# Holding W and most of x back behind an indirect gather, and spreading preparing passes and turns

## Chip, core and metric

One core of a Trainium2 chip runs the whole kernel. The metric is device time in microseconds (us). TensorE (PE) multiplies, VectorE (DVE), ScalarE (ACT) and GpSimd (POOL) work on tiles, SyncE (SP) issues most DMA transfers, ScalarE and GpSimd issue a few. Each engine runs its own program in the order in which it is written; semaphores tie the engines together.

## What is computed

```python
# x (64, 32, 512), codebook (64,), tokens (64,), weight (512, 512), scale_log, lora_A (64, 512), lora_B (512, 64)
delta = lora_B @ lora_A * (32 / 64)
cb = codebook / clip(max|codebook|, 1e-8)
scale = exp(scale_log)                           # one per row and group of 128 columns
normalized = (weight + delta) / scale
idx = searchsorted((cb[:-1] + cb[1:]) * 0.5, normalized, side='left')
w = (cb[idx] - normalized) + normalized
w_eff = w * scale + delta
x = x + x @ w_eff.T
x = x + einsum('bct,bcd->bdt', x, experts[tokens])   # experts (16, 32, 32): one matrix for each of 64 batches
```

## The kernel before

The output is computed as one product of two prepared operands. The first is z, x with each batch's 32 x 32 expert matrix (plus the identity, for the residual) applied; the second is M, the transpose of w_eff plus the identity. Both are kept in two parts of a lower-precision type, `z_hi` and `z_lo`, `m_hi` and `m_lo`, and a product is the sum of three.

- **Loads.** SyncE loads the tokens (`tok_sb`) and the scales, waits for the tokens, and issues eight transfers of x (`load_x`, two row tiles or 512 KB each) and four of W (`load_w`, 256 KB each) in a written order. ScalarE loads the codebook and both LoRA factors. GpSimd issues one indirect gather: row `tokens[p]` of the experts for each partition into `pick`. Later SyncE stores the output tiles.
- **Picked rows.** When `pick` has landed, GpSimd adds 1 to the diagonal (the "raise", L240), VectorE transposes (`turned_pick`, L519), and VectorE, ScalarE and GpSimd copy the four 32-row parts into the block-diagonal `blocks`.
- **z.** For each of 8 pairs of row tiles TensorE does 16 matmuls of x with `blocks` (`make_z`, L380). ScalarE makes `z_hi` from it (L319), TensorE subtracts `z_hi` again (`less_high`, L387), ScalarE makes `z_lo` (L324). Three pairs of PSUM banks rotate.
- **M.** W has four tiles of 128 rows, u = 0 to 3. VectorE makes `wg` = W + delta (`add_lora`, L545), `norm` = wg / scale (`normalize`, L550), `fixed` = wg + delta (`make_fixed`, L557, in the place of wg), and then `quantize`: eight steps over the codebook's thresholds, each a jump (L570) and an add (L584), and last `eff` (L591). GpSimd adds the identity into `fixed`. TensorE turns `eff` into one PSUM bank (`turn`, L398), ScalarE copies it to `m_hi` (`high_m`, L337), VectorE makes `m_lo` from the rest (`low_m`, L561).
- **Products.** For each u four products of 512 columns, n = 0 to 15, of 12 matmuls each: m_hi with z_lo, m_hi with z_hi, m_lo with z_hi, four each (`accumulate`, L407). ScalarE copies each result out (L342) and SyncE stores it. The last product is done in two halves.

The order of all this is written by hand, engine by engine. `turn(0)` stands after the eighth `make_z`; the other turns stand ahead of each fourth product.

Of the kernel before, what the change touches and what calls it, by code (L numbers as in the profile page):

```python
# [29 lines left out]
NB = 4  # L30
N_OUT = OC * NB
WARM_UP = 10

N_BANKS = 8
TURN_BANK = 0
# [7 lines left out]
def build(nc, x, codebook, tokens, weight, scale_log, lora_a, lora_bt, experts, out):  # L43
# [3 lines left out]
    with ExitStack() as ctx:  # L47
# [51 lines left out]
        delta = sb("delta", [P, OC, T])  # L99
        wg = sb("wg", [P, OC, T])  # L100
        norm = sb("norm", [P, OC, T])
        fixed = wg
        jump = sb("jump", [P, 3, T])
        acc = sb("acc", [P, T])
        eff = sb("eff", [P, 2, T])
# [31 lines left out]
        wg_ready = [sem(f"wg_ready{u}") for u in range(OC)]  # L137
        normed = [sem(f"normed{u}") for u in range(OC)]
        fixed_made = sem("fixed_made")
        fixed_ready = sem("fixed_ready")  # L140
        eff_ready = sem("eff_ready")
        turned = sem("turned")
# [39 lines left out]
        @block.sync  # L182
        def _(sp):
            sp.dma_start(tok_sb[:], tokens.rearrange("(p o) -> p o", o=1)).then_inc(tok_in, 16)
            sp.dma_start(slog[:], scale_log).then_inc(slog_in, 16)

            def load_x(i):
                sp.dma_start(x_sb[:, 2 * i:2 * i + 2], x_rows[:, 2 * i:2 * i + 2]).then_inc(x_in[i], 16)

            def load_w(u):  # L190
                sp.dma_start(w_sb[:, u], weight[u * P:(u + 1) * P]).then_inc(w_in[u], 16)

            sp.wait_ge(tok_in, 16)
            load_x(0)
            load_w(0)
            load_x(1)
            load_x(2)
            load_w(1)
            load_x(3)
            load_x(4)  # L200
            load_w(2)
            load_w(3)
            load_x(5)
            load_x(6)
            load_x(7)

            for n in range(N_OUT - 1):
                u, b = n // NB, n % NB
                sp.wait_ge(out_copied, n + 1)
                sp.dma_start(out[u * P:(u + 1) * P, b * T:(b + 1) * T], out_sb[:, n]).then_inc(stored, 16)  # L210
            for half in range(2):
                sp.wait_ge(last_copied, half + 1)
                at = (NB - 1) * T + half * HN
                sp.dma_start(out[(OC - 1) * P:OC * P, at:at + HN],
                             out_sb[:, N_OUT - 1, half * HN:(half + 1) * HN]).then_inc(stored, 16)
            sp.wait_ge(stored, 16 * (N_OUT + 1))

        @block.gpsimd
        def _(pool):
            done = [0]  # L220

            def run(ins):
                done[0] += 1
                ins.then_inc(pool_step, 1)
                return done[0]

            def need(n):
                pool.wait_ge(pool_step, n)

            need(run(nc.gpsimd.memset(ident[:], 0.0)))  # L230
            nc.gpsimd.affine_select(out=ident[:], in_=ident[:], compare_op=ALU.not_equal, fill=1.0, base=0,  # L231
                                    pattern=[[-1, P]], channel_multiplier=1).then_inc(ident_ready, 1)
            nc.gpsimd.memset(blocks[:], 0.0).then_inc(blocks_clear, 1)
# [41 lines left out]
                                            ).then_inc(search_step, 1)  # L275
                pool.wait_ge(search_step, searched[0])

            def add_identity(u):
                pool.wait_ge(fixed_made, u + 1)
                own = fixed[:, u, u * P:(u + 1) * P]  # L280
                need(run(nc.gpsimd.tensor_tensor(own, own, ident[:], ALU.add)))  # L281

            pool.wait_ge(levels_counted, 1)
            used_levels = pool.value_load(count_i[0:1, 0:1], min_val=1, max_val=L)
            add_identity(0)
            with pool.If(used_levels > SLOTS + 1):
                search_all(0)
            pool.sem_inc(fixed_ready, 1)
            for u in range(1, OC):
                add_identity(u)  # L290
            with pool.If(used_levels > SLOTS + 1):
                for u in range(1, OC):
                    search_all(u)
            pool.sem_inc(fixed_ready, OC - 1)

        @block.scalar
        def _(act):
            act.dma_start(cb_raw[:], codebook.rearrange("(o l) -> o l", o=1).broadcast_to([P, L])
                          ).then_inc(cb_in, 16)
            act.dma_start(lbt_sb[:], lora_bt).then_inc(lora_b_in, 16)  # L300
            act.dma_start(la_sb[:], lora_a).then_inc(lora_a_in, 16)

            act.wait_ge(ident_ready, 1)
            nc.scalar.activation(warm_sb[:], ident[:, 0:1], ACT.Copy).then_inc(warm, 1)
            nc.scalar.activation(minus_ident[:], ident[:], ACT.Copy, scale=-1.0).then_inc(minus_ready, 1)

            for u in range(OC):
                act.wait_ge(lora_ready, u + 1)
                nc.scalar.activation(delta[:, u], ps[:, LORA_BANKS[u]], ACT.Copy, scale=LORA_SCALE  # L309
                                     ).then_inc(delta_ready, 1)  # L310

            act.wait_ge(blocks_clear, 1)
            act.wait_ge(pick_turned, 1)  # L313
            for q in (2, 3):
                nc.scalar.activation(own_block(q), turned_block(q), ACT.Copy).then_inc(blocks_ready, 1)  # L315

            def high_z(p):
                act.wait_ge(z_ready, p + 1)
                nc.scalar.activation(pair(z_hi, p), ps[:, z_banks(p)].rearrange("t s (g n) -> t s g n", g=G), ACT.Copy  # L319
                                     ).then_inc(z_hi_ready, 1)  # L320

            def low_z(p):
                act.wait_ge(z_less_hi, p + 1)
                nc.scalar.activation(pair(z_lo, p), ps[:, z_banks(p)].rearrange("t s (g n) -> t s g n", g=G), ACT.Copy  # L324
                                     ).then_inc(z_lo_ready, 1)

            def normalize(u):
                act.wait_ge(scaled, 1)
                act.wait_ge(wg_ready[u], 1)
                for g in range(G):  # L330
                    group = slice(g * P, (g + 1) * P)
                    last = nc.scalar.activation(norm[:, u, group], wg[:, u, group], ACT.Copy, scale=rscale[:, u, g:g + 1])
                last.then_inc(normed[u], 1)

            def high_m(u):
                act.wait_ge(turned, u + 1)
                nc.scalar.activation(m_hi[:, u].rearrange("p (g o) -> p g o", g=G), turn_bank, ACT.Copy  # L337
                                     ).then_inc(m_hi_ready, 1)

            def copy_out(n):  # L340
                act.wait_ge(out_ready, n + 1)
                nc.scalar.activation(out_sb[:, n], out_bank(n), ACT.Copy).then_inc(out_copied, 1)  # L342

            for p in range(PAIRS):
                high_z(p)
                if p > 0:
                    low_z(p - 1)
            high_m(0)
            low_z(PAIRS - 1)
            for n in range(N_OUT - 1):  # L350
                copy_out(n)
                if n % NB == 2 and n // NB + 1 < OC:
                    high_m(n // NB + 1)
            for half in range(2):
                act.wait_ge(out_ready, N_OUT + half)
                nc.scalar.activation(out_sb[:, N_OUT - 1, half * HN:(half + 1) * HN], ps[:, LAST_BANKS[half], 0:HN],  # L356
                                     ACT.Copy).then_inc(last_copied, 1)

        @block.tensor
        def _(pe):  # L360
# [37 lines left out]
                    last = nc.tensor.transpose(turn_bank[:, g, :], eff[:, u % 2, g * P:(g + 1) * P], ident[:])  # L398
                last.then_inc(turned, 1)

            def accumulate(dst, u, n_cols):
                k = 0
                for mm, zz in ((m_hi, z_lo), (m_hi, z_hi), (m_lo, z_hi)):
                    if mm is m_lo:
                        pe.wait_ge(m_lo_ready, u + 1)
                    for g in range(G):
                        last = nc.tensor.matmul(dst, mm[:, u, g * P:(g + 1) * P], zz[:, g, n_cols],  # L407
                                                start=(k == 0), stop=(k == 3 * G - 1))
                        k += 1
                last.then_inc(out_ready, 1)  # L410

            def product(n):
# [6 lines left out]
                    pe.wait_ge(z_lo_ready, PAIRS)  # L419
                if n >= len(OUT_BANKS):  # L420
                    pe.wait_ge(out_copied, n - len(OUT_BANKS) + 1)
                accumulate(out_bank(n), u, slice(b * T, (b + 1) * T))

            pe.wait_ge(lora_b_in, 16)
            pe.wait_ge(lora_a_in, 16)
# [3 lines left out]
            for p in range(PAIRS):  # L429
                make_z(p)  # L430
                if p > 0:
                    less_high(p - 1)
            turn(0)
            less_high(PAIRS - 1)
            for n in range(N_OUT - 1):
                product(n)
                if n % NB == 2 and n // NB + 1 < OC:
                    turn(n // NB + 1)
            for half in range(2):
                at = (NB - 1) * T + half * HN  # L440
                accumulate(ps[:, LAST_BANKS[half], 0:HN], OC - 1, slice(at, at + HN))
# [2 lines left out]
        def _(dve):  # L444
# [108 lines left out]

            def make_fixed(u):

                dve.wait_ge(normed[u], 1)
                V.tensor_tensor(fixed[:, u], wg[:, u], delta[:, u], ALU.add).then_inc(fixed_made, 1)  # L557

            def low_m(u):
                dve.wait_ge(m_hi_ready, u + 1)  # L560
# [34 lines left out]
            normalize(0)  # L595
            need(slots_known)
            quantize(0, {1: lambda: make_fixed(0)})
            for u in range(1, OC):
                add_lora(u)
            for u in range(1, OC):  # L600
                normalize(u)
            for u in range(1, OC):
                make_fixed(u)
            quantize(1, {3: lambda: low_m(0)})
            quantize(2, {3: lambda: low_m(1)})
            quantize(3, {3: lambda: low_m(2)})
            low_m(3)


# [26 lines left out]
```

## Time and profile before

| | us |
|---|---|
| median of 3 runs | 88.3 (87.78 to 89.1) |
| profiled execution | 88.85 |
| span of its instructions | 87.0 |
| TensorE busy | 74.4 (86%) |
| VectorE busy | 59.3 (68%) |
| ScalarE busy | 33.4 (38%) |
| GpSimd busy | 8.3 (10%) |

The span runs from the first to the last instruction of the profiled execution; all times of the trace count from its start. Matmuls are pipelined and their ends are modelled, so the starts of TensorE's rows are the safer figures. The mean granted clock of TensorE was 0.939 of full speed. Of the two names with PE, PE is the matmul and PEld the weight load that runs beside it.

### The profile page before, as it was taken

The numbers are of one execution on the slowest core, as the hardware profiler recorded it, in microseconds if no ns is written. First come the engines' busy times: TensorE is split into PE (matmuls) and PEld (weight loads), VectorE is DVE, ScalarE is ACT, GpSimd is POOL, SyncE is SP. The second block draws the span as 40 slices with busy tenths as digits, with TensorE's granted clock in tenths as the row PEclk, the third lists the DMA queues.
The fourth block names the chain that finished last, engine by engine and source line by source line (L and its number), as shares of the span: only waits on it lengthen the run. The fifth ranks groups of instructions, "written<-read, shape, count | busy, mean of one in ns | idle before, by whom it ended". The sixth has DMA issues, their size and how long they took to land.

```text
span 87.0 us, 1128 instructions
## 1 busy us (share of the span) xinstructions
PE 74.4 (86%) x392; PEld 63.1 (73%) x392; DVE 59.3 (68%) x163; ACT 33.4 (38%) x46; POOL 8.3 (10%) x14
## 2 busy tenths in 40 slices
PE   3999200399999999959999999999999999999970
PEld 3964000399999999928888888888888888888960
DVE  0089409999999999999999999999998020000000
ACT  0706404504488888892222222205220242022230
POOL 6540014000300002800000000000000000000000
PEclk9999965555999999999999999999999999999998
DMA  0468999996000000000023302333033312331141
GB/s 1 136 244 253 345 388 405 385 385 253 0 0 0 8 0 0 0 4 0 9 111 128 121 26 94 121 121 119 2 121 121 121 42 86 121 121 50 71 181 60
DMA packets 5941, 10.33 MB, mean 119 GB/s; under 512 B 944, under 2 KB 1200, under 8 KB 5936
## 3 DMA queue, kind: packets, MB, share of 16 engines
q1 hardware_dynamic: 5488, 9.45, 29.8%
q0 software_dynamic: 144, 0.52, 1.7%
q10 hardware_dynamic: 304, 0.30, 1.1%
q8 instruction: 3, 0.05, 0.2%
q14 instruction: 2, 0.02, 0.1%
HBM read 6.07 MB, written 4.19 MB: 118 GB/s over the span
## 4 chain that ended last, share of the span: by engine, by line
PE 75%; DMA 13%; ACT 6%; DVE 1%; issue 1%; POOL 0%; ACTq 0%
PE ps L407 51%; PE ps L380 19%; DMA pick<-in_experts,tok_sb 9%; DMA tok_sb<-in_tokens 4%; PE ps L387 3%; ACT blocks L315 2%; PE ps L398 2%; DVE turned_pick L519 1%; ACT z_hi L319 1%; ACT z_lo L324 1%; ACT m_hi L337 1%; ACT x_sb L356 0%; POOL pick L240 0%; ACTq L313 0%
## 5 line engine op out<-in xcount | busy, mean ns | idle before, releaser
L380 PE MATMUL ps<-blocks,x_sb 128*128 128x128 f32 x128 | 17.9, 302 | 7.3 <-ACT blocks L315 7.3
L380 PEld LDWEIGHTS ps<-blocks,x_sb 128*128 128x128 f32 x128 | 17.7, 218 | 8.7 <-issue 8.1
L342 ACT ACTIVATE x_sb<-ps 128x512 f32<-128x512 f32 x15 | 9.0, 599 | 31.8 <-PE ps L407 31.8
L584 DVE TENSOR_TENSOR acc<-acc,jump 128x512 f32<-128x512 f32 x28 | 19.1, 682 | 0.1
L407 PE MATMUL ps<-z_lo,m_hi 128*128 128x512 f32 (+1 forms) x68 | 17.8, 383 | 0.7 <-ACT m_hi L337 0.7
L570 DVE TENSOR_SCALAR jump<-norm,top,top_step 128x512 f32<-128x512 f32 x32 | 17.3, 552 | 0.1
L407 PE MATMUL ps<-z_hi,m_hi 128*128 128x512 f32 (+1 forms) x68 | 17.4, 377 | 0.0
L407 PE MATMUL ps<-z_hi,m_lo 128*128 128x512 f32 (+1 forms) x68 | 17.3, 377 | 0.0
L407 PEld LDWEIGHTS ps<-z_lo,m_hi 128*128 128x128 f32 x68 | 12.1, 188 | 3.3 <-ACT m_hi L337 1.1
L407 PEld LDWEIGHTS ps<-z_hi,m_hi 128*128 128x128 f32 x68 | 12.4, 188 | 2.4
L407 PEld LDWEIGHTS ps<-z_hi,m_lo 128*128 128x128 f32 x68 | 12.4, 188 | 2.3
L319 ACT ACTIVATE z_hi<-ps 128x1024 fp32r<-128x1024 f32 x8 | 8.2, 1026 | 7.4 <-PE ps L380 7.4
L324 ACT ACTIVATE z_lo<-ps 128x1024 fp32r<-128x1024 f32 x8 | 8.2, 1022 | 0.0
L387 PE MATMUL ps<-z_hi,minus_ident 128*128 128x512 f32 x16 | 5.7, 439 | 0.2 <-ACT z_hi L319 0.2
L561 DVE TENSOR_TENSOR m_lo<-ps,m_hi 128x512 fp32r<-128x512 f32 x4 | 2.7, 683 | 3.9 <-ACT m_hi L337 3.9
L363 PE MATMUL ps<-ident 128*128 128x128 f32 x20 | 4.0, 382 | 1.5 <-POOL ident L231 1.5
L281 POOL TENSOR_TENSOR wg<-wg,ident 128x128 f32<-128x128 f32 x4 | 3.3, 828 | 18.2 <-DVE wg L557 18.1
L591 DVE SCALAR_TENSOR_TENSOR eff<-acc,scale,wg 128x128 f32<-128x128 f32 x16 | 4.6, 346 | 0.5
L363 PEld LDWEIGHTS ps<-ident 128*128 128x128 f32 x20 | 3.8, 292 | 1.5 <-POOL ident L231 1.5
L315 ACT ACTIVATE blocks<-turned_pick 32x512 f32<-32x512 f32 x2 | 2.1, 1063 | 4.3 <-DVE turned_pick L519 4.3
L366 PE MATMUL ps<-la_sb,lbt_sb 64*128 64x512 f32 x8 | 3.7, 598 | 0.1
L309 ACT ACTIVATE delta<-ps 128x512 f32<-128x512 f32 x4 | 2.4, 597 | 3.5 <-PE ps L366 3.5
(64 smaller groups left out, 42.9 us busy)
## 6 DMA issues: line engine op xcount, KB each, us to landing
x_sb<-in_x SPq DMA_DIRECT2D x8, 512.0 KB, 9.2
out<-x_sb SPq DMA_DIRECT2D x15, 256.0 KB, 2.5
w_sb<-in_weight SPq DMA_DIRECT2D x4, 256.0 KB, 8.8
out<-x_sb SPq DMA_DIRECT2D x2, 128.0 KB, 1.9
lbt_sb<-in_lora_bt ACTq DMA_DIRECT2D x1, 128.0 KB, 4.0
la_sb<-in_lora_a ACTq DMA_DIRECT2D x1, 128.0 KB, 3.7
cb_raw<-in_codebook ACTq DMA_DIRECT2D x1, 32.0 KB, 3.6
tok_sb<-in_tokens SPq DMA_DIRECT2D x1, 0.5 KB, 3.1
```

Of the source, the lines that this page charges most:

```text
L315: nc.scalar.activation(own_block(q), turned_block(q), ACT.Copy).then_inc(blocks_ready, 1)
L319: nc.scalar.activation(pair(z_hi, p), ps[:, z_banks(p)].rearrange("t s (g n) -> t s g n", g=G), ACT.Copy).then_inc(z_hi_ready, 1)
L324: nc.scalar.activation(pair(z_lo, p), ps[:, z_banks(p)].rearrange("t s (g n) -> t s g n", g=G), ACT.Copy).then_inc(z_lo_ready, 1)
L342: nc.scalar.activation(out_sb[:, n], out_bank(n), ACT.Copy).then_inc(out_copied, 1)
L363: nc.tensor.matmul(ps[:, FIRST_Z_BANK, 0:P], ident[:], ident[:], start=True, stop=True)
L366: nc.tensor.matmul(ps[:, LORA_BANKS[u]], lbt_sb[:, u * P:(u + 1) * P], la_sb[:], start=True, stop=True).then_inc(lora_ready, 1)
L380: last = nc.tensor.matmul(z_bank(r)[:, g], x_sb[:, r, g * P:(g + 1) * P], blocks[:, r], start=(g == 0), stop=False, skip_group_check=True)
L387: last = nc.tensor.matmul(z_bank(r), minus_ident[:], z_hi[:, :, r * P:(r + 1) * P], start=False, stop=True, skip_group_check=True)
L407: last = nc.tensor.matmul(dst, mm[:, u, g * P:(g + 1) * P], zz[:, g, n_cols], start=(k == 0), stop=(k == 3 * G - 1))
L570: return run(V.tensor_scalar(jump[:, s % 3], norm[:, u], top[:, s:s + 1], top_step[:, s:s + 1], ALU.is_gt, ALU.mult))
L584: a = run(V.tensor_tensor(acc[:], acc[:], jump[:, s % 3], ALU.add))
L591: V.scalar_tensor_tensor(eff[:, u % 2, group], acc[:, group], scale[:, u, g:g + 1], fixed[:, u, group], ALU.mult, ALU.add).then_inc(eff_re ...
```

## The change

SyncE waits for the gather (`pick_in`) after the first transfer of x; W and the other seven transfers of x follow. `fixed` has a tile of its own and is made from delta and W in one fused instruction, so it waits for no norm. On VectorE tile 1 has its own add, norm and fixed row ahead of it; those of tiles 2 and 3 go into the steps of the tile before, and their norms to ScalarE, between copies out. `low_m` stands at other steps. `turn(0)` and `high_m(0)` go between the seventh and eighth pair of z; the other turns go into the fourth product of each u, ahead of its m_lo matmuls. GpSimd has the choice of the rare path (over nine used levels) once, around all four tiles.

```diff
@@ build
+TURN0_AFTER = 6
...
-        fixed = wg
+        fixed = sb("fixed", [P, OC, T])
...
             sp.wait_ge(tok_in, 16)
             load_x(0)
+            sp.wait_ge(pick_in, 16)
             load_w(0)
             load_x(1)
             load_x(2)
@@ gpsimd
-            add_identity(0)
             with pool.If(used_levels > SLOTS + 1):
-                search_all(0)
-            pool.sem_inc(fixed_ready, 1)
-            for u in range(1, OC):
-                add_identity(u)
-            with pool.If(used_levels > SLOTS + 1):
-                for u in range(1, OC):
+                for u in range(OC):
+                    complete(u)
                     search_all(u)
-            pool.sem_inc(fixed_ready, OC - 1)
+                    pool.sem_inc(fixed_ready, 1)
+            with pool.If(used_levels <= SLOTS + 1):
+                for u in range(OC):
+                    complete(u)
+                    pool.sem_inc(fixed_ready, 1)
@@ scalar
                 if p > 0:
                     low_z(p - 1)
-            high_m(0)
+                if p == TURN0_AFTER:
+                    high_m(0)
             low_z(PAIRS - 1)
             for n in range(N_OUT - 1):
+                if n % NB == NB - 1:
+                    high_m(n // NB + 1)
                 copy_out(n)
-                if n % NB == 2 and n // NB + 1 < OC:
-                    high_m(n // NB + 1)
+                if n == 0:
+                    normalize(2)
+                if n == NB:
+                    normalize(3)
@@ tensor
                     if mm is m_lo:
                         pe.wait_ge(m_lo_ready, u + 1)
+                        if next_u is not None:
+                            turn(next_u)
...
+                if p == TURN0_AFTER:
+                    turn(0)
             less_high(PAIRS - 1)
             for n in range(N_OUT - 1):
                 product(n)
-                if n % NB == 2 and n // NB + 1 < OC:
-                    turn(n // NB + 1)
@@ vector
-                dve.wait_ge(normed[u], 1)
-                V.tensor_tensor(fixed[:, u], wg[:, u], delta[:, u], ALU.add).then_inc(fixed_made, 1)
+                V.scalar_tensor_tensor(fixed[:, u], delta[:, u], 2.0, w_sb[:, u], ALU.mult, ALU.add
+                                       ).then_inc(fixed_made, 1)
...
-            for u in range(1, OC):
-                add_lora(u)
-            for u in range(1, OC):
-                normalize(u)
-            for u in range(1, OC):
-                make_fixed(u)
-            quantize(1, {3: lambda: low_m(0)})
-            quantize(2, {3: lambda: low_m(1)})
-            quantize(3, {3: lambda: low_m(2)})
+            add_lora(1)
+            normalize(1)
+            make_fixed(1)
+            quantize(1, {1: lambda: low_m(0), 3: lambda: add_lora(2), 4: lambda: make_fixed(2)})
+            quantize(2, {2: lambda: low_m(1), 3: lambda: add_lora(3), 4: lambda: make_fixed(3)})
+            quantize(3, {2: lambda: low_m(2)})
             low_m(3)
```

How the change moves instructions is shown at three places. The first is SyncE's queue from its start, before; each row is an instruction with its line in the program, the tiles it writes and reads, and the semaphores that it waits for.

```order
L184 DMA tok_sb<-in_tokens 128x1
L185 DMA slog<-in_scale_log 128x16
L188 DMA x_sb<-in_x 128x2x512 [waits tok_in]
L191 DMA w_sb<-in_weight 128x512
L188 DMA x_sb<-in_x 128x2x512 x2
```

And the same place now:

```order
L186 DMA tok_sb<-in_tokens 128x1
L187 DMA slog<-in_scale_log 128x16
L190 DMA x_sb<-in_x 128x2x512 [waits tok_in]
L193 DMA w_sb<-in_weight 128x512 [waits pick_in]
L190 DMA x_sb<-in_x 128x2x512 x2
```

Nothing changed its place; the first transfer of W waits for the gather, and everything behind it with it.

The second is TensorE around the second turn, before: the end of the third product, the turn (`ps<-ident,eff`), and the fourth product's first eight matmuls.

```order
L407 MATMUL ps<-z_hi,m_lo 128x512 [waits m_lo_ready]
L407 MATMUL ps<-z_hi,m_lo 128x512 x3
L398 MATMUL ps<-ident,eff 128x128 [waits eff_ready,m_lo_ready]
L398 MATMUL ps<-ident,eff 128x128 [waits eff_ready] x3
L407 MATMUL ps<-z_lo,m_hi 128x512 [waits m_hi_ready]
L407 MATMUL ps<-z_lo,m_hi 128x512 x3
L407 MATMUL ps<-z_hi,m_hi 128x512 x4
```

Now, from inside the fourth product to the start of the fifth, which is the first to use the turned tile:

```order
L409 MATMUL ps<-z_hi,m_hi 128x512 x4
L398 MATMUL ps<-ident,eff 128x128 [waits eff_ready,m_lo_ready]
L398 MATMUL ps<-ident,eff 128x128 [waits eff_ready] x3
L409 MATMUL ps<-z_hi,m_lo 128x512 x4
L409 MATMUL ps<-z_lo,m_hi 128x512 [waits out_copied,m_hi_ready]
L409 MATMUL ps<-z_lo,m_hi 128x512 x3
```

The turn moved back by eight matmuls; four matmuls are left between it and the first that needs its result.

The third is VectorE from the end of tile 0 (`eff`) into tile 1, before:

```order
L591 SCALAR_TENSOR_TENSOR eff<-acc,scale,wg 128x128 x4
L545 TENSOR_TENSOR wg<-w_sb,delta 128x512 x3
L550 TENSOR_TENSOR norm<-wg,rscale 128x512 x3
L557 TENSOR_TENSOR wg<-wg,delta 128x512 x3
L570 TENSOR_SCALAR jump<-norm,top,top_step 128x512 x2
L576 SCALAR_TENSOR_TENSOR acc<-jump,base,norm 128x512
```

And now:

```order
L593 SCALAR_TENSOR_TENSOR eff<-acc,scale,fixed 128x128 x4
L547 TENSOR_TENSOR wg<-w_sb,delta 128x512
L552 TENSOR_TENSOR norm<-wg,rscale 128x512
L558 SCALAR_TENSOR_TENSOR fixed<-delta,w_sb 128x512
L572 TENSOR_SCALAR jump<-norm,top,top_step 128x512 x2
L578 SCALAR_TENSOR_TENSOR acc<-jump,base,norm 128x512
L572 TENSOR_SCALAR jump<-norm,top,top_step 128x512
L563 TENSOR_TENSOR m_lo<-ps,m_hi 128x512
```

Six of nine preparing rows left this place, and m_lo of tile 0 stands two steps earlier in tile 1.

## Rows read from the trace of the kernel before

**Rows 1.** Chain that ended last: start us, us, what.
```profile
4.14 8.24 DMA pick<-in_experts,tok_sb
...
12.47 0.36 POOL pick L240
...
16.60 6.22 PE ps L380 x32
22.82 0.47 PE ps L387 x2
23.29 1.78 PE ps L380 x16
...
36.38 1.03 ACT z_hi L319
...
38.32 0.50 ACT m_hi L337
...
47.33 0.44 PE ps L398 x4
47.77 10.92 PE ps L407 x48
```

**Rows 2.** Page's queues: packets, MB, share of 16 engines over the span.
```profile
q0 software_dynamic: 144, 0.52, 1.7%
```

**Rows 3.** DMA queues, 5.0 to 7.5 us, share within that stretch.
```profile
q1 hardware_dynamic: 412, 0.78, 93.9%
```

**Rows 4.** DMA queues, 7.5 to 9.0 us.
```profile
q1 hardware_dynamic: 107, 0.21, 43.4%
q0 software_dynamic: 40, 0.16, 32.3%
```

**Rows 5.** DMA queues, 9.0 to 10.5 us.
```profile
q0 software_dynamic: 77, 0.29, 56.0%
q1 hardware_dynamic: 113, 0.22, 43.9%
```

**Rows 6.** DMA queues, 10.5 to 12.5 us.
```profile
q1 hardware_dynamic: 364, 0.69, 93.0%
q0 software_dynamic: 27, 0.07, 9.6%
```

**Rows 7.** All DMA packets, 12.4 to 20.9 us.
```profile
DMA packets 1733, 3.31 MB, mean 389 GB/s; under 512 B 122, under 2 KB 122, under 8 KB 1732
```

**Rows 8.** Stretches: us, PE PEld DVE ACT POOL busy (x), PEclk, DMA, GB/s.
```profile
11.00:12.00 1.00, 0.00 (x0) 0.00 (x0) 0.00 (x0) 0.00 (x0) 0.00 (x0) 0.71 1.02 381
...
21.00:22.00 1.00, 1.00 (x8) 1.00 (x8) 1.00 (x3) 0.41 (x1) 0.04 (x1) 0.67 0.10 35
```

**Rows 9.** VectorE's timeline: start us, us, instruction.
```profile
9.51 0.22 DVE L517 TENSOR_TENSOR step<-held 128x64 f32<-128x64 f32 x1
...
17.65 0.67 DVE L545 TENSOR_TENSOR wg<-w_sb,delta 128x512 f32<-128x512 f32 x1
...
29.80 1.89 DVE L545 TENSOR_TENSOR wg<-w_sb,delta 128x512 f32<-128x512 f32 x3
...
46.20 1.00 DVE L570 TENSOR_SCALAR jump<-norm,top,top_step 128x512 f32<-128x512 f32 x2
...
56.73 1.00 DVE L570 TENSOR_SCALAR jump<-norm,top,top_step 128x512 f32<-128x512 f32 x2
```

**Rows 10.** TensorE's timeline at the first product, with idle time before.
```profile
38.86 1.20 PE L407 MATMUL ps<-z_lo,m_hi 128*128 128x512 f32 x4 [0.66 <-ACT m_hi L337]
39.90 1.08 PE L407 MATMUL ps<-z_hi,m_hi 128*128 128x512 f32 x4
```

**Rows 11.** The x tile: duration ns min/median/max, first and last start; landings.
```profile
L188 SPq DMA_DIRECT2D x_sb<-in_x x8: 382/498/1333, 3.9 to 10.6; - x8
...
DMA to landing us min/median/max: 1.9/2.5/11.4
```

**Rows 12.** ScalarE's timeline at the second turn.
```profile
47.86 0.59 ACT L337 ACTIVATE m_hi<-ps 128x512 fp32r<-128x512 f32 x1
```

More of the change, by code:

```diff
@@ L139, in build @@
         fixed_made = sem("fixed_made")
+        identity_added = sem("identity_added")
         fixed_ready = sem("fixed_ready")
@@ L219, in _ @@
         def _(pool):
[L220 to L230, printed above, removed]
+            nc.gpsimd.memset(ident[:], 0.0).then_inc(pool_step, 1)
+            pool.wait_ge(pool_step, 1)
             nc.gpsimd.affine_select(out=ident[:], in_=ident[:], compare_op=ALU.not_equal, fill=1.0, base=0,
@@ L276, in search_all, with complete @@
                 pool.wait_ge(search_step, searched[0])
-            def add_identity(u):
+            def complete(u):
                 pool.wait_ge(fixed_made, u + 1)
                 own = fixed[:, u, u * P:(u + 1) * P]
-                need(run(nc.gpsimd.tensor_tensor(own, own, ident[:], ALU.add)))
+                nc.gpsimd.tensor_tensor(own, own, ident[:], ALU.add).then_inc(identity_added, 1)
+                pool.wait_ge(identity_added, u + 1)
             pool.wait_ge(levels_counted, 1)
             used_levels = pool.value_load(count_i[0:1, 0:1], min_val=1, max_val=L)
-            add_identity(0)
             with pool.If(used_levels > SLOTS + 1):
-                search_all(0)
-            pool.sem_inc(fixed_ready, 1)
-            for u in range(1, OC):
-                add_identity(u)
-            with pool.If(used_levels > SLOTS + 1):
-                for u in range(1, OC):
-                    search_all(u)
-            pool.sem_inc(fixed_ready, OC - 1)
+                for u in range(OC):
+                    complete(u)
+                    search_all(u)
+                    pool.sem_inc(fixed_ready, 1)
[3 more added lines that the diff above has]
+                    pool.sem_inc(fixed_ready, 1)
         @block.scalar
@@ L399, in turn, with accumulate @@
                 last.then_inc(turned, 1)
-            def accumulate(dst, u, n_cols):
+            def accumulate(dst, u, n_cols, next_u=None):
                 k = 0
@@ L421, in product @@
                     pe.wait_ge(out_copied, n - len(OUT_BANKS) + 1)
-                accumulate(out_bank(n), u, slice(b * T, (b + 1) * T))
+                turns = b == NB - 1 and u + 1 < OC
+                accumulate(out_bank(n), u, slice(b * T, (b + 1) * T), u + 1 if turns else None)
             pe.wait_ge(lora_b_in, 16)
```

1 line of the change is left out of this document (removed).

## Prediction

> **What bounds the kernel now.** I read the chain of waits first, then the DMA queues in short windows, the granted clock, and the timelines of VectorE and TensorE. The chain [rows 1] shows two stretches. Up to 16.60 us it is a chain of transfers and preparation: the indirect gather of the picked rows is issued at 4.14 and ends 8.24 us later, at 12.38, and from there a fixed row of small steps (raise, VectorE transpose, block copies) takes 4.22 us until the first z matmul. From 16.60 on TensorE is the chain nearly without a break: eight pairs of z, then 16 products (48 matmuls in 10.92, so 0.2275 each and 2.73 a product). Two breaks remain: 36.38 to 38.86, where ScalarE makes z_hi, z_lo and m_hi one after the other, and three turns of 0.44 each. The products are untouched, so the change can act on three places: the landing of the gather, the break before the products, and the turns.
>
> **Why the gather is late.** The page of queues [rows 2] gives the gather's queue, q0, 144 packets and 1.7% of the time of all 16 DMA engines; of a span of 87.0 that is 1.48 us of work. It takes far longer because x and W share the engines. Before 7.5 us the windows show q1 alone, at 93.9% with 0.78 MB, which is x's first transfer and W's first [rows 3]. From 7.5 to 9.0 q0 gets 32.3% and q1 43.4% [rows 4]; from 9.0 to 10.5 it is 56.0% and 43.9%, together full [rows 5]; after 10.5 the last 27 packets of q0 crawl beside 93.0% of q1 [rows 6].
>
> **Part 1: W and most of x wait for the gather.** SyncE now stops before the first W transfer until the gather has landed; behind that wait stand all four W transfers and seven of the eight of x. The new landing is not in the trace, so it is bounded. Early end: q0 begins at 7.5 and has every engine, 7.5 + 1.48 = 9.0; but VectorE's last preparing step ends at 9.73 [rows 9], so with GpSimd's raise of 0.36 ahead of it [rows 1] nothing before about 9.4 helps. Late end: the 27 packets left at 10.5 go on at the pace of [rows 5], 77 in 1.5 us, which is 0.5 more and ends at 11.0. Middle: the 40 packets by 9.0 stay as they are, since their start may be the gather's own; what q0 then still needs, 56.0% of 1.5 and 9.6% of 2.0, is 1.03 us of all engines, and ends at 10.0. I take **10.0**, because from 9.0 on the rows show full engines and q1 is what fills them. Gain: 12.38 - 10.0 = **2.4 us** (1.4 to 3.0).
>
> What waits behind: with bytes flowing at the 389 GB/s of [rows 7], W's first and x's second (0.79 MB) need 2.0 us. Issue to first bytes is at most 1.5, as the first x is issued at 3.9 [rows 11] and 0.78 MB moved between 5.0 and 7.5. So x's second pair is there by 14.2 with half a microsecond for landing. TensorE, which starts z at 16.60 - 2.4 = 14.2 with the pair it has, wants it after half of the 6.22 us of two pairs, at 17.3. VectorE wants W's first at 17.65 - 2.4 = 15.25 [rows 9]. The last x has 4.72 MB / 389 GB/s = 12.1 us to come, 24 or so, and is wanted at 32. Cost on the path: nothing, covered by some 2 us at W's first and 3 us at x's second; without that cover each late microsecond is one on the path.
>
> **The clock.** TensorE's granted clock falls between 11 and 12, while TensorE has no work (busy 0.00), and comes back between 21 and 22, some 5 us into z [rows 8]: in between it is at the lower level, 1.2 of 2.4 GHz, and the first two z pairs take 6.22 instead of 2 x 1.78 [rows 1]. With z at 14.2 the fall still comes first, so I carry the same loss over: **0**. Ends: none of the loss (2.7 gained) to half as much again (1.3 lost); half a microsecond either way goes into the range, as the three timed runs before differ by 1.3 in all.
>
> **Part 2: turn(0) and m_hi(0) move into z.** The turn costs 0.44 on TensorE between the seventh and eighth pair, where before it was hidden in the wait for z_hi(7). After the eighth pair the chain is then z_hi 1.03, the subtraction 0.47 and the product [rows 1]: with a handover 1.54, instead of 2.48 (36.38 to 38.86), as ScalarE has done m_hi(0) ahead. 2.48 - 0.44 - 1.54 = **0.5 gained**. Its cover is eff(0), done before the adds that start at 29.80 [rows 9], so by 27.4, and wanted near 32. If ScalarE has not finished m_hi(0) when the eighth pair is done (0.2 us of room by its pace) the gain shrinks to nothing at worst.
>
> **Part 3: turns inside the fourth product.** The turn itself is 0.44 as before. But m_hi is now wanted four matmuls (0.91) after it; it needs 0.59 [rows 12] and two handovers of 0.04 (m_hi's 38.82 to 38.86, [rows 1, 10]), 0.67. That fits by 0.24, except that TensorE no longer loads the next weights a matmul ahead: the group behind a wait for m_hi took 1.04 from 38.86 to 39.90, against 0.91 [rows 10]. 3 x 0.13 = **0.4 lost**. Ends: 0, and 3 x 0.66 = 2.0 if each of the three waits is as long as the one of [rows 10].
>
> **Part 4: VectorE.** Three adds, three norms and three fixed rows went together between eff(0) and tile 1 (1.89 us for the three adds, the other kinds alike) [rows 9]; now one of each stands there, 3.6 us less, two norms go to ScalarE's idle time, and the other adds and fixed rows go into tiles 1 and 2. The fixed row as one fused instruction of the same size costs at most 0.07 more. None of it is on the path before: the products never waited for eff. After: low_m(0) stands early in tile 1, at about 31.3 (27.4, three rows of 0.6, a fifth of the tile), and m_hi(0) comes at about 34.2 (the turn at 32.6, ScalarE's z_lo, then 0.59), so VectorE waits some 2.9; with the rest of tile 1, 9.7, it ends near 43.9. TensorE wants eff(1) at 36.0 + 3 x 2.73 + 8 x 0.2275 = 46.0. Room 2.1. Tile 2 costs 10.53 (46.20 to 56.73) [rows 9] + 0.6 + 0.67 = 11.8 against TensorE's 11.5 for four products and a turn: room 1.8, then 2.8 at tile 3. ScalarE's norm is four passes of 128 columns, each below the 0.59 of a pass of 512 [rows 12]: at most 2.4, from the first copy out at 39.3 to 41.7, and tile 2 wants it at 43.9. Priced at **0**; if the room is gone, TensorE waits microsecond for microsecond in the middle of a product. The separate tile for the fixed row, the branch in GpSimd and its identity adds stand on no waiting engine.
>
> **Sum.** -2.4 - 0.5 + 0.4 + 0 = -2.5. On the profiled execution: span 87.0 to 84.5, own time 88.85 to 86.35 with the same 1.85 outside the span. It is 0.55 above the median of the runs, 88.3, so the median goes to **85.8**, 2.8% less.
>
> **Rivals.**
> - *The gather is late of itself.* In 7.5 to 9.0 the two queues fill 75.7% of the engines only [rows 4], though the gather had 104 packets to go at the end of them; it could be that its descriptors come out slowly while VectorE runs its preparing steps to 9.73, and that taking x and W away does not help. If the 51 packets per microsecond of [rows 5] are the pace of the gather itself, 104 packets after 9.0 end at 11.0, and with the tail that [rows 6] show for its last engine at 11.4 to 12.4. Gain 0 to 1.0 there: 87.2 to 88.2, middle 87.7. Against it: from 9.0 to 10.5 the two queues add up to 99.9%, so the gather waited for engines there and not for descriptors. The Trainium skill, "SBUF — State Buffer", section "Who interferes with whom", says that a DMA issued by GpSimd and stalled beside a VectorE operation is starved of port time for its descriptors, and by it this rival would be the forecast; the quarter of free engines agrees with it, the full engines after 9.0 do not.
> - *x and W come too late*: the slower side. If x's second pair lands as late after its issue as the slowest x did, 11.4 us [rows 11], it is there at about 10.7 + 11.4 = 22.1 and is wanted at 17.3: 4.8 us, and TensorE falls to its low level again, up to 2.7 more: 85.8 + 4.8 = 90.6 to 93.3. It decides from a landing later than 6.6 us after issue, and makes the kernel 2% slower from some 8 to 11, by what the clock does. Against: that transfer stood among the 3.31 MB of [rows 7], x's second behind 0.26 MB of W alone.
> - *VectorE becomes late.* If each tile takes 1 us more than reckoned (GpSimd's identity adds beside it, a wait for ScalarE's norm), eff(2) misses its place and TensorE waits 1 to 2 us: 86.8 to 87.8.
>
> **How the numbers follow.** Forecast 85.8, chance 0.68; gather late of itself 0.20; VectorE late 0.07; x and W late 0.05. Two per cent is 1.77 us, about what a measurement of this kernel can tell from no change. The forecast's own terms reach from 84.6 (landing at 9.4, turns at nothing) to 87.0 (landing at 11.0 and some longer waits), of which about a tenth lies above 86.5: faster 0.62, same 0.33, slower 0.05. For 8 in 10 the range takes in most of the first rival: 84.6 to 87.6.
>
> **What would show it.** The gather's end in the chain near 10.0, with q0 near all of the engines between 9 and 10 and no q1 beside it; first z matmul near 14.2, no wait for x; 1.5 us instead of 2.5 from the last pair to the first product; a wait of VectorE at low_m(0) of about 3 us; waits of TensorE for m_hi of 0.1 to 0.2 at the three later turns, and none for eff. A landing after 11.4, or a wait of TensorE for eff or x, makes the forecast wrong.

## The result and the profile after

| | before | after |
|---|---|---|
| median of 10 runs each, us | 88.44 (87.78 to 89.7) | 85.34 (84.45 to 88.11) |
| ratio of times | | 0.9638, 95% interval 0.9586 to 0.9691 |
| profiled execution, us | 88.85 | 84.51 |
| its span, us | 87.0 | 82.7 |

The changed kernel is 3.6% faster; the forecast was 85.8, or 2.8%. In some executions TensorE takes 7.2 us for the LoRA product instead of about 4, z then starts at 16.4 or later and the run comes out some 2 to 3 us longer; the ratios (not the medians) leave out these runs and all others more than 1.5% above the fastest of their kernel, and of the three profiles with the long LoRA product (no_wait, fill and dve_batched) only stretches that it does not touch are read below.

The chain of waits of the changed kernel first (start us, us, what):

```profile
1.17 3.33 DMA slog<-in_scale_log
...
9.64 0.13 DVE step L519
9.77 1.17 DVE turned_pick L521
...
11.03 1.06 ACT blocks L310
...
13.44 5.41 PE ps L380 x32
18.85 0.47 PE ps L387 x2
...
30.58 0.44 PE ps L398 x4
31.02 1.80 PE ps L380 x16
...
32.84 1.03 ACT z_hi L314
...
33.92 0.73 PE ps L387 x2
34.65 10.02 PE ps L409 x44
...
67.87 12.01 PE ps L409 x64
```

Beside [rows 1] the gather is gone from the chain. What leads to z now is the transfer of the scales and VectorE's preparing steps after it; the transpose starts right behind the last of them. The tile `pick` (duration ns min/median/max, first and last start) shows that its raise had been done some 0.3 us earlier, at 8.9 + 0.45:

```profile
L230 POOL DMA_INDIRECT pick<-in_experts,tok_sb x1: 1171/1171/1171, 4.2 to 4.2; - x1
L234 POOL TENSOR_SCALAR pick<-pick x1: 454/454/454, 8.9 to 8.9; 128x32 f32<-128x32 f32 x1
L521 DVE STREAM_TRANSPOSE turned_pick<-pick x1: 1236/1236/1236, 9.7 to 9.7; 128x1024 f32<-128x1024 f32 x1
...
DMA to landing us min/median/max: 4.6/4.6/4.6
```

The DMA queues of the changed kernel between 6.5 and 8.0 us (packets, MB, share) answer [rows 3, 4]: q0 has nearly all the engines, and 114 of its 144 packets go in this stretch.

```profile
q0 software_dynamic: 114, 0.47, 83.6%
q1 hardware_dynamic: 19, 0.02, 3.2%
```

The clock, in the same columns as [rows 8]: it is granted in full while TensorE is idle from 10 to 13.2, drops to the lower level (1.2 of 2.4 GHz) just ahead of z, and is back in the fourth microsecond of z.

```profile
12.00:13.00 1.00, 0.00 (x0) 0.00 (x0) 1.00 (x7) 0.97 (x2) 0.11 (x1) 1.00 1.15 309
13.20:13.40 0.20, 0.00 (x0) 0.00 (x0) 0.20 (x5) 0.00 (x0) 0.00 (x0) 0.94 0.66 256
14.00:15.00 1.00, 1.00 (x6) 1.00 (x6) 1.00 (x8) 0.00 (x0) 0.00 (x0) 0.50 1.01 354
...
16.00:17.00 1.00, 1.00 (x7) 1.00 (x7) 1.00 (x3) 0.00 (x0) 0.00 (x0) 0.61 0.94 313
17.00:18.00 1.00, 1.00 (x11) 1.00 (x10) 1.00 (x2) 0.90 (x1) 0.00 (x0) 1.00 1.04 397
```

VectorE's timeline of the changed kernel, with idle time before, for `m_lo` of tile 0 and `eff` of tiles 1 and 2:

```profile
32.61 0.69 DVE L563 TENSOR_TENSOR m_lo<-ps,m_hi 128x512 fp32r<-128x512 f32 x1 [1.79 <-ACT m_hi L332]
...
41.38 1.14 DVE L593 SCALAR_TENSOR_TENSOR eff<-acc,scale,fixed 128x128 f32<-128x128 f32 x4
...
53.50 1.14 DVE L593 SCALAR_TENSOR_TENSOR eff<-acc,scale,fixed 128x128 f32<-128x128 f32 x4
```

And TensorE's timeline there, at the first product and around the second and third turn:

```profile
34.49 1.09 PE L409 MATMUL ps<-z_lo,m_hi 128*128 128x512 f32 x4
35.41 1.09 PE L409 MATMUL ps<-z_hi,m_hi 128*128 128x512 f32 x4
...
44.50 0.60 PE L398 MATMUL ps<-ident,eff 128*128 128x128 f32 x4
44.85 1.17 PE L409 MATMUL ps<-z_hi,m_lo 128*128 128x512 f32 x4
45.87 1.11 PE L409 MATMUL ps<-z_lo,m_hi 128*128 128x512 f32 x4
46.81 1.07 PE L409 MATMUL ps<-z_hi,m_hi 128*128 128x512 f32 x4
...
55.88 0.60 PE L398 MATMUL ps<-ident,eff 128*128 128x128 f32 x4
```

`eff` is finished about 2.0 and 1.2 us ahead of the turns that read it (42.52 against 44.50, 54.64 against 55.88). The first product needs no wait for m_hi. Behind the second turn the weight load of the group at 45.87 waits for it, in PEld's timeline:

```profile
45.78 0.76 PEld L409 LDWEIGHTS ps<-z_lo,m_hi 128*128 128x128 f32 x4 [0.19 <-ACT m_hi L332]
```

Where the 4.3 us between the two spans are (the products end at 84.3 and 79.9; behind them 0.1 us is lost again, so the rows add up to 4.4):

| stretch | before, us | after, us | difference |
|---|---|---|---|
| start to the first z matmul | 16.60 | 13.44 | -3.16 |
| first two pairs of z | 6.22 | 5.41 | -0.81 |
| from there to the second group of the first product | 17.08 | 16.56 | -0.52 |
| from that group to the end of the products | 44.36 | 44.46 | +0.10 |

### The profile page after: what moved, and what is told of

It reads as the page before. It is cut to its first block, busy times and chain, and to the rows that moved or that the text cites. A ratio compares the mean times of both kernels' runs of the same rounds, so it can differ in the third digit from the quotient of the medians.

```text
span 82.7 us, 1134 instructions
## 1 busy us (share of the span) xinstructions
PE 74.3 (90%) x392; PEld 62.8 (76%) x392; DVE 58.4 (71%) x161; ACT 36.2 (44%) x54; POOL 8.3 (10%) x14
## 4 chain that ended last, share of the span: by engine, by line
PE 79%; DVE 8%; ACT 4%; DMA 4%; issue 1%; SPq 0%; ACTq 0%
PE ps L409 53%; PE ps L380 20%; PE ps L387 4%; DMA slog<-in_scale_log 4%; ACT blocks L310 3%; PE ps L398 2%; DVE turned_pick L521 1%; ACT z_hi L314 1%; DVE tree L492 1%; DVE tree L498 1%; DVE e_p L494 1%; ACT x_sb L356 0%; SPq L186 0%; DVE e_k L468 0%; DVE cb L482 0%
## 5 line engine op out<-in xcount | busy, mean ns | idle before, releaser
L380 PEld LDWEIGHTS ps<-blocks,x_sb 128*128 128x128 f32 x128 | 16.8, 209 | 4.7 <-issue 4.2
L380 PE MATMUL ps<-blocks,x_sb 128*128 128x128 f32 x128 | 17.1, 293 | 3.4 <-ACT blocks L310 3.4
L409 PEld LDWEIGHTS ps<-z_hi,m_hi 128*128 128x128 f32 x68 | 12.4, 188 | 2.4
L276 POOL TENSOR_TENSOR fixed<-fixed,ident 128x128 f32<-128x128 f32 x4 | 3.2, 804 | 35.4 <-DVE fixed L558 35.4
L363 PE MATMUL ps<-ident 128*128 128x128 f32 x20 | 4.6, 429 | 1.5 <-POOL ident L225 1.5
L363 PEld LDWEIGHTS ps<-ident 128*128 128x128 f32 x20 | 4.3, 331 | 1.5 <-POOL ident L225 1.5
L593 DVE SCALAR_TENSOR_TENSOR eff<-acc,scale,fixed 128x128 f32<-128x128 f32 x16 | 4.6, 347 | 0.5
L332 ACT ACTIVATE m_hi<-ps 128x512 fp32r<-128x512 f32 x4 | 2.4, 600 | 5.0 <-PE ps L398 5.0
```

The lines of the kernel that those rows point to most:

```text
L276: nc.gpsimd.tensor_tensor(own, own, ident[:], ALU.add).then_inc(identity_added, 1)
L363: nc.tensor.matmul(ps[:, FIRST_Z_BANK, 0:P], ident[:], ident[:], start=True, stop=True)
L380: last = nc.tensor.matmul(z_bank(r)[:, g], x_sb[:, r, g * P:(g + 1) * P], blocks[:, r], start=(g == 0), stop=False, skip_group_check=True)
L593: V.scalar_tensor_tensor(eff[:, u % 2, group], acc[:, group], scale[:, u, g:g + 1], fixed[:, u, group], ALU.mult, ALU.add).then_inc(eff_re ...
```

## Experiments

The theory: the gather was late because x and W shared the engines; with them out of the way VectorE's preparing steps (end 9.7) set the start of z; and the moves are worth the half microsecond of the break. The rivals: the gather's pace is its own; the gain is the moves' and not the wait's; the gain is the clock's. Ratios are to the kernel before on the same chip. The repeat, W's first transfer ahead, x behind and the longer warm-up come out over 2% faster than the kernel before; the gains of the wait alone, the moves alone, the late turn and VectorE's old order are not clear of 2%.

**The wait alone**, put into the kernel before:

```diff
             load_x(0)
+            sp.wait_ge(pick_in, 16)
             load_w(0)
```

> The kernel before, with nothing changed but the one wait for the gather ahead of W. Theory (the gather was slow because x and W shared the engines; VectorE's transpose, ready at 9.7 us, is then the bound): the gather lands near 8.8, the first z matmul starts at 13.4 to 13.6 instead of 16.6, and the time falls by 3.0 +- 0.4 us, 85.4; the break before the products stays 2.5 us. Rival (the gain comes mostly from the turns and the spread preparing passes): under 1 us gained, 87.5 to 88.4.

Median 85.82, ratio 0.9794 (0.9695 to 0.9892); the gather landed 5.0 us after its issue. By the ratio the gain is 1.8 us (0.9 to 2.7), less than the 3.0 expected; the span of the profile, 83.8, is 3.2 shorter than that of the kernel before. TensorE's timeline of this kernel:

```profile
13.59 5.44 PE L381 MATMUL ps<-blocks,x_sb 128*128 128x128 f32 x32 [3.30 <-ACT blocks L316]
...
35.06 1.19 PE L408 MATMUL ps<-z_lo,m_hi 128*128 128x512 f32 x4 [0.67 <-ACT m_hi L338]
36.09 1.09 PE L408 MATMUL ps<-z_hi,m_hi 128*128 128x512 f32 x4
37.56 1.20 PE L408 MATMUL ps<-z_hi,m_lo 128*128 128x512 f32 x4 [0.38 <-DVE m_lo L562]
```

The wait alone brings z to 13.59, as in the changed kernel. The break before the products stays, and a new wait follows: VectorE makes `m_lo` of tile 0 only at 36.83, behind three adds, three norms and three fixed rows, and TensorE wants it sooner than before. In the kernel before, the same places of VectorE's and of TensorE's timeline are

```profile
39.86 0.68 DVE L561 TENSOR_TENSOR m_lo<-ps,m_hi 128x512 fp32r<-128x512 f32 x1
```

```profile
40.82 1.07 PE L407 MATMUL ps<-z_hi,m_lo 128*128 128x512 f32 x4
```

with some 0.3 us to spare. VectorE's chain hangs on the gather too, through the transpose: its `m_lo` comes 3.0 us earlier than before, as much as z starts earlier. TensorE comes to its first product 3.8 us earlier, because the first two pairs also take 5.44 instead of 6.22, and that is more than the room.

**The moves alone**, the changed kernel without the wait:

```diff
             load_x(0)
-            sp.wait_ge(pick_in, 16)
             load_w(0)
```

> The changed kernel without the wait for the gather; all moves of turns and preparing passes stay. Theory: the gather lands near 12.4 as before, the first z matmul starts near 16.6, and only the 0.4 to 0.5 us before the products remain: 87.9 to 88.1. Rival (the moves carry the gain): 86 or less.

Median 87.18, ratio 0.988 (0.9814 to 0.9947), faster than the 87.9 to 88.1 expected. The two ratios multiply to 0.9676, which the whole change's interval covers. DMA queues from 6.5 to 8.0 us, same columns as above:

```profile
q1 hardware_dynamic: 202, 0.35, 63.9%
q0 software_dynamic: 43, 0.18, 39.5%
```

The gather gets 43 packets through here instead of 114, and landed after 6.1 us. So it is shown that the loads beside the gather slow it, but by how much varies: it took 8.2 in the profile of before, 8.2 again in a repeat, 6.1 here and 6.8 in before_fill below; with the wait in the changed place 4.6 to 5.8 in eight profiles.

**W's first transfer ahead of the wait**, the rest behind:

```diff
-            sp.wait_ge(pick_in, 16)
             load_w(0)
+            sp.wait_ge(pick_in, 16)
```

> The changed kernel with the first W transfer, 256 KB, ahead of the wait instead of behind it. Theory (the gather waits for what stands on the engines in front of it, so the harm grows with the bytes let in ahead): its first packets come 0.6 to 0.7 us later (0.26 MB at 389 GB/s), it lands near 9.5, VectorE's transpose moves from 9.7 to about 9.9, and the time is 0 to 0.4 us above the changed kernel. Rival (any transfer beside the gather costs the whole 3 us, for example because SyncE's descriptors get in its way): landing after 11 and 2 us or more slower.

Median 85.14, ratio 0.9628 (0.956 to 0.9696): no difference from the changed kernel. But the gather took 6.3 us with these 256 KB ahead, longer than in any of the eight profiles without them. DMA queues, 6.5 to 8.0 us:

```profile
q1 hardware_dynamic: 132, 0.23, 49.3%
q0 software_dynamic: 23, 0.09, 15.9%
```

I expected the gather's start to move; it starts at the same 6.7 and gets up to pace later. Between 7.0 and 7.5 and between 7.5 and 8.0 the engines are busy only 0.57 and 0.50 of the time, though most of the gather is still to come; so a lack of engine time alone does not explain the slow start, and what else the loads take from the gather stays open. The first z matmul is at 14.62 instead of 13.44, but the two pairs take 5.16 and end at 19.78. In the two profiles of the unedited changed kernel they end at 18.85 (5.41) and at 19.92 (6.52 from 13.40). The four runs here have a mean granted clock of 0.974 to 0.980, those of the repeat beside them 0.955 to 0.975; so the clock may give back what the later start costs, which is argued and not shown.

**All of x behind the wait**:

```diff
-            load_x(0)
             sp.wait_ge(pick_in, 16)
+            load_x(0)
```

> The changed kernel with the first x transfer behind the wait too. Theory: the gather starts earlier still, near 6, and lands near 8, but VectorE is ready only at 9.7, so nothing is gained by that; x's first pair is issued at about 8.2 and lands 3.5 to 4 us later, near 12, ahead of the first z matmul at 13.4: time within 0.3 us of the changed kernel. Rival (z waits for x now): the first z matmul at 14 or later and the time up by the difference.

Median 85.35, ratio 0.9622 (0.9566 to 0.9678). The tile `pick` of this kernel:

```profile
L234 POOL TENSOR_SCALAR pick<-pick x1: 374/374/374, 8.4 to 8.4; 128x32 f32<-128x32 f32 x1
L521 DVE STREAM_TRANSPOSE turned_pick<-pick x1: 1234/1234/1234, 9.6 to 9.6; 128x1024 f32<-128x1024 f32 x1
```

The raise comes half a microsecond sooner and the transpose at the same 9.6. VectorE is the bound, and a still earlier gather is worth nothing here.

**The first turn back behind the eighth pair**:

```diff
-TURN0_AFTER = 6
+TURN0_AFTER = 7
```

> The changed kernel with the first turn and its copy after the eighth pair of z again, as before. Theory: from the end of the last pair's matmuls to the first product it takes 2.4 to 2.5 us again instead of 1.7, the 0.44 of the turn between the pairs goes, so 0.4 to 0.5 us slower than the changed kernel: about 85.8. Rival (m_hi's copy is hidden anyway, for example beside z_lo): no difference, 85.3.

Median 86.36, ratio 0.9829 (0.9765 to 0.9893), 1.0 us above the changed kernel's 85.34: more lost than the half microsecond of the break. VectorE's timeline of this kernel tells why:

```profile
30.75 0.54 DVE L572 TENSOR_SCALAR jump<-norm,top,top_step 128x512 f32<-128x512 f32 x1
35.07 0.69 DVE L563 TENSOR_TENSOR m_lo<-ps,m_hi 128x512 fp32r<-128x512 f32 x1 [3.78 <-ACT m_hi L332]
...
43.84 1.14 DVE L593 SCALAR_TENSOR_TENSOR eff<-acc,scale,fixed 128x128 f32<-128x128 f32 x4
```

`low_m(0)` stands early in VectorE's program and now stops it for 3.78 us instead of 1.79. `eff` of tile 1 comes 2.5 us later than in the changed kernel, and TensorE's m_lo groups of tiles 1 and 2 start 0.3 us late each (1.21 and 1.24 behind the group before, instead of 0.91).

**VectorE in the old order**: adds, norms and fixed rows of tiles 1 to 3 together again, `low_m` at step 3, no norm on ScalarE; the rest as changed.

```diff
-            add_lora(1)
-            normalize(1)
-            make_fixed(1)
-            quantize(1, {1: lambda: low_m(0), 3: lambda: add_lora(2), 4: lambda: make_fixed(2)})
-            quantize(2, {2: lambda: low_m(1), 3: lambda: add_lora(3), 4: lambda: make_fixed(3)})
-            quantize(3, {2: lambda: low_m(2)})
+            for u in range(1, OC):
+                add_lora(u)
+            for u in range(1, OC):
+                normalize(u)
+            for u in range(1, OC):
+                make_fixed(u)
+            quantize(1, {3: lambda: low_m(0)})
+            quantize(2, {3: lambda: low_m(1)})
+            quantize(3, {3: lambda: low_m(2)})
```

> The changed kernel with VectorE's preparing passes together between tile 0 and tile 1 and low_m at the old places, as before, and all norms on VectorE; the wait and the turns stay as changed. Theory (VectorE is off the path in both orders): within 0.3 us of the changed kernel, no wait of TensorE for eff. Rival (the spread is what lets the earlier turns go without a wait): TensorE waits for eff(1) inside the fourth product, 0.5 to 2 us slower.

Median 86.18, ratio 0.9768 (0.9696 to 0.9839). I had expected no difference, as the products never waited for `eff`. That missed; as z started only at 16.37 in the profile of that run, the same kernel ran once more:

> The changed kernel with VectorE's old order again, for a profile in which z starts near 13.4. Its timed runs were 0.9 us above the changed kernel at the same mean granted clock. Theory: m_lo(0) is ready near 37.5, so TensorE waits for it inside the first product, and for m_lo(1) inside the fifth, 0.2 to 1.0 us together; no wait for eff. Rival: TensorE waits for eff(1) at the second turn.

86.71 us. TensorE's timeline and, below it, VectorE's:

```profile
38.39 1.19 PE L405 MATMUL ps<-z_hi,m_lo 128*128 128x512 f32 x4 [0.90 <-DVE m_lo L559]
```

```profile
37.66 0.68 DVE L559 TENSOR_TENSOR m_lo<-ps,m_hi 128x512 fp32r<-128x512 f32 x1
```

No wait for `eff`, but 0.90 for `m_lo` of tile 0, the same wait as in the wait-only kernel and longer, as the products start without a break. The new order does not bring time by itself; it keeps VectorE from being the next bound. The edit takes back the spread passes and the earlier `low_m` together. By the rows, six rows of 0.6 us fewer or two steps of 1.06 us earlier would each make up the 0.90, an estimate; no run separates the two.

**Matmuls in TensorE's gap** ahead of z, in the changed kernel: eight 128 x 128 multiplications of the identity, whose result nobody reads.

```diff
             pe.wait_ge(minus_ready, 1)
+            for _ in range(8):
+                nc.tensor.matmul(ps[:, FIRST_Z_BANK, 0:P], ident[:], ident[:], start=True, stop=True)
             for p in range(PAIRS):
```

> The changed kernel with eight more matmuls of the identity into an unused bank, between the LoRA matmuls (end near 9.9 us) and the first z matmul (13.4), which computes nothing new. Theory (the first two pairs of z still pay the lower granted clock: 5.4 us against 3.6 at full clock, and more in some runs): the clock stays full, the first two pairs take 3.6 to 3.8, and the time falls by 1.5 to 2.5 us below the changed kernel, to 83.0 to 83.8, with less spread between runs. Rival (the clock falls whatever TensorE does there, or the pairs then wait for x or for ScalarE): 85.3 or more.

Median of five 83.31, ratio 0.9485 (0.9343 to 0.9628). Its three runs of 82.94, 83.19 and 83.31 had a mean granted clock of 1.0 and are below every run of the changed kernel (lowest 84.45); a fourth, 84.85, had 0.979. These are the fastest runs here, and the ratio rests on them alone; in the profile (86.66) z starts only at 16.78, behind a LoRA product of 7.19, so the two pairs at full clock behind an early gather are seen only through the times of those three runs.

**The same filling in the kernel before** (17 matmuls behind the LoRA product):

> The kernel before with 17 matmuls of the identity between its LoRA matmuls (end near 9.3) and its first z matmul (16.6). Theory (the lower clock costs the kernel before as much as the changed one, so it is no part of the change): the first two pairs take 3.6 to 3.8 instead of 6.2 us and the time falls by 2 to 3 us, a ratio of 0.965 to 0.975. Rival (the change also took the clock's loss away by closing the gap): no more than 1 us to gain here.

Median 88.35, ratio 1.0068 (1.0021 to 1.0114). TensorE's timeline:

```profile
15.22 3.81 PE L381 MATMUL ps<-blocks,x_sb 128*128 128x128 f32 x32 [0.85 <-ACT blocks L316]
...
39.21 0.98 PE L408 MATMUL ps<-z_hi,m_lo 128*128 128x512 f32 x3 [2.01 <-DVE m_lo L564]
```

The 2 to 3 us expected did not come. In this profile (87.42, the fastest of the ten runs) the granted clock stays at 1.0 and the pairs take 3.81 instead of 6.22, so the clock's loss is real, and is gone; TensorE then stands 2.01 us for `m_lo` of tile 0. Six of the ten runs have a mean clock of 0.98 and are in the median no slower than the four with 1.0. In the kernel before, time won on z beyond the 0.3 us of room is lost again at `m_lo`, unless VectorE starts earlier too. So the clock alone is not the gain of the change.

**Warming longer**, in the changed kernel: 18 instead of 10 rounds of identity matmuls at the start, and ScalarE's copies into `blocks` ahead of its LoRA copies.

```diff
-WARM_UP = 10
+WARM_UP = 18
```

> The changed kernel with 18 matmuls of the identity instead of 10 ahead of the LoRA matmuls, which then end near 13.2 us, just ahead of z, and ScalarE's block copies ahead of its LoRA copies. Theory (what is left ahead of the products is the lower granted clock in the first two pairs): TensorE works without a gap from 1.5 us on, the first two pairs take 3.6 to 3.8 us instead of 5.2 to 6.8, z starts at 13.4 as before it, and the time is 1.6 to 2.5 us under the changed kernel, a ratio to the kernel before of 0.935 to 0.95. Rival (the clock falls all the same, or the later LoRA copies hold up z_hi or VectorE): 0.96 or more.

Median 85.04, ratio 0.9637 (0.9588 to 0.9687): the same as the changed kernel, and a miss. TensorE's timeline:

```profile
1.51 5.82 PE L363 MATMUL ps<-ident 128*128 128x128 f32 x36 [1.51 <-POOL ident L225]
7.27 3.70 PE L366 MATMUL ps<-la_sb,lbt_sb 64*128 64x512 f32 x8
13.97 5.44 PE L380 MATMUL ps<-blocks,x_sb 128*128 128x128 f32 x32 [3.01 <-ACT blocks L305]
```

The extra rounds moved the LoRA product by 1.2 us only and left a gap of 3.0; the clock still fell, near 15.0, a microsecond after z had begun, and the pairs took 5.44 (5.41 in the changed kernel). Work ahead of the gap did not help; work in the gap did.

**Repeats.** The changed kernel again, beside the experiments on placing the wait, and the kernel before again, one execution:

> The changed kernel once more, beside the three that follow. Theory and rival alike expect a ratio to the kernel before of 0.96 to 0.97, with a gather of 4.6 to 5.5 us from issue to landing.

> The kernel before once more, for a second profile of its gather. Theory (the gather waits its turn among packets of x and W, whose place differs from run to run): landing anywhere from 6 to 8.5 us after issue, with q1 on the engines throughout. Rival (a fixed cost of its own): 8.2 again within 0.2.

85.19 (ratio 0.963, 0.9558 to 0.9702), with the landing at 4.9 and z at 13.40; and 88.97 with the landing at 8.2 and z at 16.69 (both landings are counted from the issue). The 8.2 is what the rival of a fixed cost expected of the repeat; the 6.1 and 6.8 above, with the same loads in the same order, speak against a fixed cost. Three runs of the repeated changed kernel have a mean clock of 0.955 to 0.959 and took 85.06 to 85.55; those of the kernel before beside them with nearly that clock (0.957 to 0.961) took 87.51 or more. So the gain is there at equal mean clocks too.

## Why the prediction was right, and where not

- **The landing** (2.4 gained): the mechanism was right, the size was not. It measured 3.16. The landing was at 8.8, not at 10.0, and the step that failed is "the 40 packets by 9.0 stay as they are, since their start may be the gather's own". Without W behind it, the gather's first packet starts at 6.7 instead of 7.7, and from 7.0 to 7.5 it has 97.9% of the engines. From there the early end of the bounds is what holds: nothing before VectorE's 9.73, and the transpose started at 9.69. Against 12.85 before, that is the 3.16; the bound's 3.0 left out 0.1 us between the landing, the raise and the transpose.
- **What waits behind the wait** (0): right. No wait of TensorE for x, and VectorE takes W's first tile at 14.48, without a wait behind the step before it.
- **The clock** (0 carried over): missed by 0.8 in this profile. The fall does come ahead of z, at 13.4 here and between 12.0 and 12.5 in the repeat, but the same loss does not follow from that: the clock is back between 16.5 and 17.0 here and between 19 and 20 there. The pairs took 5.16 to 6.76 in the profiles with z at 13.4 to 14.6, so this term is not a constant; the runs of the changed kernel fall into two groups by it, spans of 82.7 to 82.9 at a mean clock of 0.979 and 83.4 to 83.9 at 0.956 to 0.959.
- **The turn into z** (0.5 gained): 0.52, though not put together as reckoned. From the eighth pair to the first product it took 1.67 (32.82 to 34.49) instead of 1.54; the first group took 0.92 instead of 1.04, as it no longer starts behind a wait.
- **The turns inside the products** (0.4 lost): 0.1. The waits are there, 0.2 at each of the three turns, but in the weight load. The matmul groups behind m_hi start only about 0.03 late (45.87 to 46.81 is 0.94, against 0.91). These waits of the weight load were almost no wait of the matmuls.
- **VectorE** (0): the sum's term was right and the reason for it wrong. The wait at `low_m(0)` was 1.79 instead of 2.9, and the room before `eff` 2.0, 1.2 and 2.1 instead of 2.1, 1.8 and 2.8. But "none of it is on the path before" looked only at `eff`. With VectorE in its old order TensorE waits 0.38 to 2.01 us for m_lo as soon as it comes to the products earlier than the gather alone makes it. The new order of VectorE is a condition of what the break and a faster z gain (not of the landing's gain, which moves VectorE as well), and the prediction did not see that; it added up by luck, because the change contains it.
- **The rival that the gather is late of itself** is out: VectorE was as busy up to 9.7 as before, and the gather took 4.6 us, with 47 packets from 7.0 to 7.5 where the rival reckoned 51 a microsecond. By the Trainium skill, "SBUF — State Buffer", section "Who interferes with whom", a DMA issued by GpSimd and stalled beside VectorE would lack port time for its descriptors. These traces show no stall by VectorE alone, as holding back other transfers cured it (6.1 to 8.2 without the wait, 4.6 to 5.8 with it, VectorE's steps up to 9.7 the same); how the other transfers hold the gather up is open, as the engines were half free beside W's first transfer. x and W too late, and VectorE too late, did not come.

The sum missed by 1.8 on the profiled execution (2.5 forecast, 4.3 measured) and by 0.5 on the median, because the profile before lay above its median and the one after below. Landing, clock and turns all came out on the same side of the forecast, so that the median is so close is in part luck. One thing stays open: the moves alone gave 1.2%, about 1.0 us (0.5 to 1.6), of which the break explains 0.5; the rest may be the varying landing or the freed `m_lo`, and no run separates them.

## What to carry to other kernels

A small gather at the head of the path gains from having the DMA engines to itself, down to the next bound (here VectorE's 9.7): look in short windows at which queue holds the engines while it runs, and hold bulk loads behind it if their users have room. Before pricing an earlier start, look for the next operand with little room, every one of them and not only the one that the change speaks of: here it was m_lo with 0.3 us, and edits that look worthless alone (the early `low_m`, the spread passes) were what let the gains beyond the landing through. Ask also whether that operand starts from the same event and so moves along. An instruction placed early in an in-order program stops everything behind it until its producer is done: here `low_m` early was good only with the turn early.

## What the runs showed of the hardware

- With 256 KB more queued behind 512 KB of x, a gather of 0.52 MB took 6.3 us instead of 4.6 to 5.8: it starts at the same 6.7 and gets 23 packets through between 6.5 and 8.0 instead of 114, while the engines are about half free from 7.0 to 8.0.
- TensorE's granted clock fell at 13.4 us in the changed kernel, after 3.4 us of idling at full grant, and between 12.0 and 12.5 in its repeat; in the kernel with the longer warm-up it fell near 15.0, with TensorE a microsecond into z. Eight matmuls in the gap ahead of z kept the mean at 1.0 in four of five runs; eight more rounds ahead of the gap did not.
- The LoRA product took 3.7 to 4.3 us in some executions and 7.19 in others, with the granted clock recorded as 1.0 in both.
